# Two of four cross-attention query projections moved into the loop over head pairs

### What is the reference?

```python
def _L0_xattn_ref(queries, keys, values, boxes, Wq, bq, Wk, bk, Wv, bv, Wo, bo, Wg, bg):
    ...
    g = jax.nn.relu(jnp.einsum('bnmd,hd->bhnm', emb, Wg) + bg[None, :, None, None])
    q = (queries @ Wq.T + bq).reshape(b, nq, H, D_K).transpose(0, 2, 1, 3)
    k = (keys @ Wk.T + bk).reshape(b, nk, H, D_K).transpose(0, 2, 1, 3)
    v = (values @ Wv.T + bv).reshape(b, nk, H, D_V).transpose(0, 2, 1, 3)
    a = jnp.einsum('bhqd,bhkd->bhqk', q, k) / jnp.sqrt(jnp.float32(D_K))
    mn = jax.nn.softmax(jnp.log(jnp.clip(g, 1e-06, None)) + a, axis=-1)
    out = jnp.einsum('bhqk,bhkd->bqhd', mn, v).reshape(b, nq, H * D_V)
    return out @ Wo.T + bo
...
x = _layernorm(x + _L0_attn_ref(x, ...), axis=-1)
x = _layernorm(x + _L0_xattn_ref(x, ctx_1024, ctx_1024, fside_BxSx4_0, ...), axis=-1)
x = _layernorm(x + _L0_ffn_ref(x, ...), axis=-1)
```

### Which lines change?

The third and fourth query projections are issued inside the loop, on TensorE at the ends of steps 2 and 4, behind the transposes of pairs 0 and 2. Both now go to the spare bank, behind the four value projections there. ScalarE empties them at the ends of its steps 3 and 4, behind its copies of the probabilities of pairs 1 and 2. The scores of pairs 4 and 6 wait for those evictions. Scores before them wait for the second projection's eviction only.

```diff
--- before.py
+++ after.py
@@ -207,15 +207,16 @@
         SPARE, TRANSPOSED = 4, (5, 6)
         USES = ([("v", SPARE)] + [("v", bank) for bank in TRANSPOSED] + [("v", SPARE)] * 13
                 + [("v", 0), ("a", 1), ("v", 2), ("a", 3), ("a", 0), ("v", 2), ("a", 1)]
-                + [("a", 3), ("a", 0), ("a", 1), ("a", 2)]
-                + [("a", SPARE)] * 4
+                + [("a", 3), ("a", 0)]
+                + [("a", SPARE)] * 6
                 + [("a", SPARE)] * 2
                 + [("a", 0), ("a", SPARE), ("a", 1), ("a", SPARE), ("a", 0)]
                 + [("v", 1), ("v", 2)]
                 + [("v", 3)])
         RING, BANK = [who for who, _ in USES], [bank for _, bank in USES]
-        G0, PNT, OUT1, X1T, XQ, XV, KV, XNT, KT, SS, SST, OUT2 = 0, 16, 18, 21, 23, 27, 31, 32, 34, 38, 39, 40
+        G0, PNT, OUT1, X1T, XV, KV, XNT, KT, SS, SST, OUT2 = 0, 16, 18, 21, 25, 31, 32, 34, 38, 39, 40
         XK = (17, 19, 20, 22)
+        XQ = (23, 24, 29, 30)
         QRY = (33, 35, 36, 37)
         AFTER_SCORES = (PNT, XK[0], OUT1, XK[1], QRY[0], QRY[1])
 
@@ -545,8 +546,8 @@
                 mm.then_inc(s_ring, 1)
                 project(b, XK[3], xwk, 3, ctx_t)
                 pe.wait_ge(s_ring_v, taken(b, X1T))
-                for n in range(4):
-                    project(b, XQ + n, xwq, n, xc_t)
+                for n in range(2):
+                    project(b, XQ[n], xwq, n, xc_t)
 
                 def cross_values(u):
 
@@ -558,10 +559,14 @@
                     mm.then_inc(s_ring, 1)
 
                 cross_values(0)
-                pe.wait_ge(s_ring_a, taken(b, XQ + 3))
+                pe.wait_ge(s_ring_a, taken(b, XQ[1]))
 
                 def scores2(p):
                     i = CH + p
+                    if p == 4:
+                        pe.wait_ge(s_ring_a, taken(b, XQ[2]))
+                    if p == 6:
+                        pe.wait_ge(s_ring_a, taken(b, XQ[3]))
                     if p >= 2:
                         pe.wait_ge(s_exp, b * 4 * NPAIR + 4 * (i - 1))
                     for t in range(NT):
@@ -592,6 +597,8 @@
                         values(s - 3, CH)
                     if 2 <= s < CH + 2:
                         transposes(s - 2, CH)
+                    if s == 2 or s == 4:
+                        project(b, XQ[2 if s == 2 else 3], xwq, 2 if s == 2 else 3, xc_t)
                     if not last and s == CH + 1:
                         queries(b, 2)
                     if not last and s >= CH and s < CH + 2:
@@ -1206,8 +1213,8 @@
                         step = nc.scalar.activation(kx[:, c, :], o[:, cc * S:(cc + 1) * S], ACT.Identity,
                                                     bias=bk[:, c:c + 1])
                     step.then_inc(s_ring_a, 1)
-                for n in range(4):
-                    o = bank(b, XQ + n)
+                def cross_queries(n):
+                    o = bank(b, XQ[n])
                     for cc in range(2):
                         c = 2 * n + cc
                         step = nc.scalar.activation(q_t[:, c, :], o[:, cc * S:(cc + 1) * S], ACT.Identity,
@@ -1218,6 +1225,8 @@
                     o = bank(b, XV + u)
                     nc.scalar.activation(v2[:, u // 2, (u % 2) * 512:(u % 2 + 1) * 512], o, ACT.Copy).then_inc(s_ring_a, 1)
 
+                for n in range(2):
+                    cross_queries(n)
                 cross_values(0)
                 for s in range(STEPS):
                     i = CH + s
@@ -1247,6 +1256,10 @@
                                              bias=bv[:, s - 3:s - 2]).then_inc(s_ota, 1)
                     if 2 <= s < CH + 2:
                         take_probs(CH + s - 2, 4 * P)
+                    if s == 3:
+                        cross_queries(2)
+                    if s == 4:
+                        cross_queries(3)
                     if not last and s == CH + 1:
                         queries(b, 2)
                     if not last and CH <= s < CH + 2:
```

### What does the profiler show before the change?

One profiled execution on the slowest core, in us unless ns is written; L12 is line 12 of the kernel. 1 busy time (PEld: TensorE's weight loads), 2 busy tenths in 40 slices (PEclk: granted clock), 3 DMA queues, 4 the chain that ended last, 5 costly groups with the idle time before them and its releaser, 6 DMA issues.

```text
span 1285.2 us, 17957 instructions
## 1 busy us (share of the span) xinstructions
PE 1159.8 (90%) x6449; PEld 802.5 (62%) x6465; DVE 826.8 (64%) x1956; ACT 655.5 (51%) x1526; POOL 351.4 (27%) x443
## 2 busy tenths in 40 slices
PE   4159999999998999899999999998999789999997
PEld 3047666756675666567666756675676556666665
DVE  5976787587858685966787587858663622424343
ACT  2456566566656665666566566656643512122211
POOL 0622245134404430532245134404430400000000
PEclk9679999999999999999999999999999989999999
DMA  7110000000000000000000000000003000000000
GB/s 256 32 57 21 26 9 1 28 18 10 1 29 18 10 7 23 26 1 21 26 10 1 29 17 10 1 28 9 1 1 131 6 0 1 17 1 17 1 17 17
DMA packets 14770, 29.95 MB, mean 23 GB/s; under 512 B 4762, under 2 KB 8602, under 8 KB 13082
## 3 DMA queue, kind: packets, MB, share of 16 engines
q1 hardware_dynamic: 14682, 28.81, 6.9%
HBM read 25.03 MB, written 3.77 MB: 22 GB/s over the span
## 4 chain that ended last, share of the span: by engine, by line
PE 60%; DVE 25%; POOL 6%; issue 5%; ACT 3%; SPq 1%; DMA 1%; another core or an unknown queue 0%; POOLq 0%; DVEq 0%; ACTq 0%
PE psS L369 10%; PE psS L664 7%; PE psO L689 6%; POOL ee L1343 5%; PE psO L458 5%; PE psT L477 5%; PE psS L606 4%; PE psO L495 4%; PE psS L525 4%; DVE ee L906 4%; DVE nmx L897 4%; DVE g L848 3%; PE psO L556 2%; PE psS L570 2%; PE psS L440 2%
## 5 line engine op out<-in xcount | busy, mean ns | idle before, releaser
L1343 POOL TENSOR_TENSOR ee<-ee,rec 128x512 f32<-128x512 f32 (+1 forms) x256 | 244.7, 966 | 248.4 <-DVE rec L910 248.4
L1186 ACT ACTIVATE ee<-psS,sbias,q_r 128x130 f32<-128x130 f32 (+1 forms) x256 | 128.0, 512 | 102.9 <-DVE sbias L829 102.8
L1232 ACT ACTIVATE ee<-psS,nmx 128x256 f32<-128x256 f32 x256 | 100.5, 476 | 82.3 <-DVE nmx L897 82.3
L495 PE MATMUL psO<-pt,v 128*64 128x256 f32 (+1 forms) x1024 | 125.1, 365 | 13.2 <-ACT pt L1174 12.3
L477 PE MATMUL psT<-ident,ee 128*128 128x128 f32 x896 | 123.5, 278 | 7.6 <-POOL ee L1343 7.5
L1299 ACT ACTIVATE g<-psS,inb 128x512 f32<-128x512 f32 x64 | 43.8, 688 | 169.3 <-DVE g L1061 157.8
L477 PEld LDWEIGHTS psT<-ident,ee 128*128 128x128 f32 x896 | 98.6, 141 | 48.4 <-POOL ee L1343 33.5
L664 PE MATMUL psS<-g,w_a 128*128 128x512 f32 x256 | 118.0, 604 | 0.8 <-ACT g L1289 0.8
L458 PE MATMUL psO<-kron,feat 128*128 128x256 f32 x448 | 115.9, 380 | 0.0
L689 PE MATMUL psO<-w_b,g 128*128 128x256 f32 x512 | 115.6, 379 | 0.0
L897 DVE TENSOR_REDUCE nmx<-psS 128x4 f32<-128x1024 f32 x64 | 78.1, 1221 | 55.6 <-PE psS L570 55.6
(11 more groups left out here) (179 smaller groups left out, 2070.4 us busy)
## 6 DMA issues: line engine op xcount, KB each, us to landing
w_b<-lr_d SPq DMA_DIRECT2D x24, 192.0 KB
inb<-in_x SPq DMA_DIRECT2D x8, 256.0 KB, 2.6
inb<-in_x_t SPq DMA_DIRECT2D x8, 256.0 KB, 2.6
inb<-in_box_i SPq DMA_DIRECT2D x8, 256.0 KB, 3.3
inb<-in_ctx_t SPq DMA_DIRECT2D x8, 256.0 KB, 2.7
w_a<-in_w_in SPq DMA_DIRECT2D x1, 2048.0 KB, 7.6
w_b<-in_w SPq DMA_DIRECT2D x1, 2048.0 KB, 12.2
out<-g SPq DMA_DIRECT2D x16, 128.0 KB, 1.8
```

What stands on the lines that cost most here:

```text
L495: mm = nc.tensor.matmul(o, lhs, rhs, start=(j == 0), stop=(j == NT - 1))
L1186: nc.scalar.activation(ee[:, s % 3, t, hh, 0:n], psS[:, 2 * (s % 2) + hh, lo:lo + n], ACT.Exp, bias=sbias[:, s, j:j + 1], scale=q_r[:, t, ...
L1232: nc.scalar.activation(ee[:, i % 3, t, hh, NULLS:NULLS + S], psS[:, 2 * (i % 2) + hh, t * S:(t + 1) * S], ACT.Exp, bias=nmx[:, i, j:j + 1] ...
L1343: return nc.gpsimd.tensor_tensor(dst, ee[:, i % 3, t, :, lo:lo + n], rec[:, i, 2 * t:2 * t + 2].unsqueeze(2).broadcast_to([P, 2, n]), ALU. ...
```

### What were the times without the change?

| what | value |
|---|---|
| time, median of 3 | 1287.31 us (1285.84 to 1287.95) |
| profiled execution: its time, its span | 1287.08 us, 1285.2 us |
| TensorE (PE) busy | 1159.8 us, 90% of the span |
| VectorE (DVE) busy | 826.8 us, 64% |
| ScalarE (ACT) busy | 655.5 us, 51% |
| GpSimd (POOL) busy | 351.4 us, 27% |
| chain that ended last: PE, DVE, POOL, issue | 60%, 25%, 6%, 5% |

### What was predicted before the run?

TensorE bounds the kernel at large, but runs in step with a loop inside cross attention. A loss of 5.6 us against 2.4 gained, handed on at 3.1 us over 8 passes, gives 25 us: 1311.5 us, range 1303 to 1320.

### Faster or slower?

Run time went up by 2.8%.

The changed kernel takes 1323.34 us (median of 4 runs, 1318.63 to 1325.50) against 1287.12 us before: a ratio of 1.0277, 95% interval 1.0248 to 1.0306. It is 36.2 us slower. The profiled execution took 1325.50 us, with a span of 1323.6 us.

What follows compares the result with a forecast made beforehand.

Steps and rivals of the forecast that it cites:

- Direction and cause: Slower by over 0.2% (chance 0.93): the third projection must wait for the last value copy, its eviction for pair 1's probabilities.
- A head start of 3.5 us in the first scores: Cross attention loop: half of 7.07 us of query projections moves behind step 0; VectorE's other work leaves about 2.4 us.
- From the scores of pair 2 to those of pair 4: Cross attention loop: 6.8 us to scores 3, then 6.1 to scores 4; 12.9 us in place of 7.36, a loss of 5.6.
- The delay handed on at 3.1 us a pass: After scores 4 VectorE works almost without a gap on what TensorE waits for, so 3.1 us a pass stays.
- The fourth projection's eviction had time: In the loop, ScalarE's eviction of the fourth projection has time; no size was given.
- 8 passes at 3.1 us give 25 us: Whole kernel: the delay of 3.1 us a pass over 8 passes gives 25 us, a little less in the last.
- The strongest rival: Loop: early evictions keep the head start, projections fill TensorE's waits, 2.4 us a pass gained, near 1268 us; faster: chance 0.04.

### Why was the prediction wrong in its size?

The forecast was 1311.5 us, between 1303 and 1320; the kernel took 1323.34. The main cause of the measured 36.2 us: the third query projection is emptied by ScalarE behind the probabilities of pair 1, and the scores of pair 4 wait 2.90 us for that in every pass. With its wait for the last value copy (1.18 us) the loop falls back by 3.1 us a pass, 26.4 us in all (1313.05 us against 1286.63 with the falls of the clock taken away). Behind the 2.90 us wait TensorE's clock fell to 1.2 GHz in five of eight passes of the profiled execution, which makes up most of the rest, about 10 us. With that wait filled by extra matmuls the kernel took 1313.05 us in place of 1323.34; with the third projection put back ahead of the loop and the fourth left in it, 1279.74 us, less than the 1286.63 us of before.

- **Direction and cause: right.** The prediction said that the move is paid back where the third projection meets the spare bank and ScalarE's order. With the fourth projection put back ahead of the loop and only the third left in it, the kernel took 1323.41 us.
- **A head start of 3.5 us in the first scores, of which VectorE leaves 2.4: right.** Before, the first maxima had an idle time of 2.42 us before them; now there is none (they start at 268.45, when VectorE ends its other work). The scores of pair 2 come 12.66 us after the start of the first query projection in place of 15.18, so 2.5 us of the head start is left there.
- **From the scores of pair 2 to those of pair 4, 12.9 us in place of 7.36: right.** Measured 13.09 us, of which 7.03 to the scores of pair 3 (predicted 6.8) and 6.06 from there (predicted 6.1). ScalarE kept the order that this sum assumed: it stood idle for 4.42 us up to 283.19, waiting for the maxima of pair 3, though the third projection was done at 280.81, and emptied it at 285.89, behind the exponentials and the probabilities. The Trainium skill, in "TensorE: Matmul & The Clock Gate", section "Architectural detail: the array is 16× 32×32, not 1× 128×128", says that ScalarE and VectorE take their instructions in strict order. The 4.42 us agree with it.
- **The delay handed on at 3.1 us a pass: right where the clock held.** Those passes take 123.60 to 123.62 us in place of 120.48. VectorE began the maxima of pair 4 3.2 us later in its pass than before and those of pair 5 3.1 us later, with no idle time between, so nothing took the delay back. The fourth projection's eviction had time, as predicted: the scores of pair 6 wait for nothing.
- **8 passes at 3.1 us give 25 us: the step that failed.** The delay itself was 26.4 us, but the sum took the matmuls behind the new waits at the rate of before. It had worked out that the scores of pair 4 would stand still for ScalarE, and put what such a wait does to TensorE itself at nothing. In the disturbed passes the product with the values took up to 1.97 us in place of 1.08, and a pass was 4.7 to 5.9 us longer in place of 3.1. That term is 10.3 us, as the filled wait shows, and 1311.5 + 10.3 = 1321.8 us would have been within 2 us of the measurement. The range, up to 1320 us, had no room for it.
- **The strongest rival, that the evictions arrive early enough and the time falls to 1268 us: not taken.** With ScalarE emptying the third projection ahead of the exponentials of pair 3 the long wait and the falls vanished, yet the kernel was still 0.96% slower than before. The third projection still waited 1.17 us for the last value copy, which left nothing of the head start at the scores of pair 4, and the scores of pair 5, behind the fourth projection, came 2.4 us later in the pass than before.

On the clock, idling 0.97 us in place of 2.90 before the scores of pair 4 gave 10.3 us back. The Trainium skill, in "TensorE: Matmul & The Clock Gate", section "HAM oscillation — how this bites in real kernels", describes a loop whose waits for DMA let the clock fall at every turn, and advises an arrangement that keeps TensorE warm. The filled wait agrees with the advice. Here the same wait of 2.90 us brought a fall in five passes of eight, and again in five of eight with only the third projection in the loop, so a wait of this length was no sure fall.

One part stays open. In the profiled execution of the changed kernel the last pass, from its transposes of x1 to the feed-forward tree, took 68.59 us where the filled one took 65.57 and the kernel before 62.33. The 3.0 us between the first two are a sixth fall: the clock held behind the 2.90 us wait there but was at 1.2 GHz from 1054 to 1060 us, and the transposes took 1.92 us in place of 1.09. The waits just before that (1.80 us the longest) stand in the kernel before and in the filled one at the same place, with no fall; what brought it here is not shown. In the seven passes ahead of it the changed kernel took 10.3 us more than the filled one (873.89 against 863.62), and those are the five falls behind the 2.90 us wait.

### What carries over to other kernels?

When work is moved behind a point in a loop, follow the engine that empties its result: the copy runs behind everything that its engine has in front of it, and whoever needs it waits for all of that. The sum from the old trace's own chain was good to 0.2 us over 13 us. Then look at each wait of TensorE that the sum creates, and price it twice: by its length, and by the matmuls behind it at the slow rate. If such a wait can't be removed, work that fills it can be worth more than it costs.

### What did the runs show of the hardware that was not expected?

- With the third projection emptied earlier, the waits of TensorE in the loop were at most 1.38 us (1.80 in the last pass), and its clock stayed at 2.4 GHz in all eight passes of the profiled execution; so it did with the long wait filled, down to 0.97 us. With the wait of 2.90 us the clock fell to 1.2 GHz in five of eight passes, and with only the third projection in the loop, which leaves that wait, in five of eight as well.
- The same program in the same order, with the same 2.90 us in each pass, lost between 0 and 2.7 us to it (123.62 to 126.36 us a pass, first to sixth). The times of the changed kernel spread over 6.9 us (1318.63 to 1325.50) where those of the kernel before spread over 2.1 us (1285.84 to 1287.95).
